# Attention loop: local probabilities turned first, compressed ones last, behind all scores

### What does this kernel compute?

```python
cs = jnp.einsum('bhsd,bcd->bhsc', q, ck) * scale
cs = jnp.where(cmask, cs, -1000000000.0)
sink_s = jnp.einsum('bhsd,hd->bhs', q, sink_k) * scale
attn = jax.nn.softmax(jnp.concatenate([cs, sink_s[..., None]], axis=-1), axis=-1)
ctx_c = jnp.einsum('bhsc,bcd->bhsd', attn[..., :C], cv) + attn[..., C:] * sink_v[None, :, None, :]
...
ls = jnp.einsum('bhsd,bhtd->bhst', q, lk) * scale
lattn = jax.nn.softmax(jnp.where(lmask, ls, -1000000000.0), axis=-1)
ctx_l = jnp.einsum('bhst,bhtd->bhsd', lattn, lv)
merged = 0.5 * (ctx_c + ctx_l)
out = merged.transpose(0, 2, 1, 3).reshape(B, S, NH * HD) @ Wo + bo
```

### What was edited?

The order of the three blocks becomes 0, 1, 2, all behind the four heads' scores. The context starts with the local products, and the compressed product stands behind them, ahead of the product with the low part. On VectorE the low part of the compressed probabilities (`low_probs`) waits for the third copy instead of the first, and the split of the next input tile (`low_h`) goes ahead of it.

```diff
-        t_order = (2, 0, 1)
+        t_order = (0, 1, 2)
...
                 def turn_probs(u, parts, nxt2=True):
-                    if parts[0] == 2:
-                        pe.wait_ge(s["ent_prob"], u + 1)
-                    else:
-                        pe.wait_ge(s["prob_ready"], u + 1)
-                        pe.wait_ge(s["prob_own"], u + 1)
-                    if nxt2 and parts[0] != 2:
+                    pe.wait_ge(s["prob_ready"], u + 1)
+                    pe.wait_ge(s["prob_own"], u + 1)
+                    if nxt2:
                         pe.wait_ge(s["qk_biased"], u + 3)
                     for c in parts:
+                        if c == 2:
+                            pe.wait_ge(s["ent_prob"], u + 1)
...
                 def context(u, nxt2=True):
                     pe.wait_ge(s["v_out"], u + 1)
-                    pe.wait_ge(s["p_ready"], 3 * u + 1)
...
-                    t.matmul(psum[:, V_BANK, :], cvs[0], ent[0], start=True, stop=True)
+                    for c in range(2):
+                        pe.wait_ge(s["p_ready"], 3 * u + 1 + c)
+                        for h in range(HG):
+                            t.matmul(psum[:, V_BANK, h * P:(h + 1) * P], v_ring[:, slot_of_v(u, c), h * HD:(h + 1) * HD], probT[:, c, h, :],
+                                     start=(c == 0 and h == 0), stop=True, skip_group_check=True)
+                    pe.wait_ge(s["p_ready"], 3 * u + 3)
+                    t.matmul(psum[:, V_BANK, :], cvs[0], ent[0], start=False, stop=True, skip_group_check=True)
                     if not paired(u):
                         t.matmul(psum[:, V_BANK, :], cvs[1], ent[0], start=False, stop=True, skip_group_check=True)
-                    for c in range(2):
-                        pe.wait_ge(s["p_ready"], 3 * u + 2 + c)
-                        for h in range(HG):
-                            t.matmul(psum[:, V_BANK, h * P:(h + 1) * P], v_ring[:, slot_of_v(u, c), h * HD:(h + 1) * HD], probT[:, c, h, :],
-                                     start=False, stop=True, skip_group_check=True)
                     pe.wait_ge(s["p_low"], u + 1)
...
                 def step(u, prev=True, nxt=True, nxt2=True, weights=True, outs=True):
-                    score(u, range(HG - 1))
+                    score(u, range(HG))
                     if prev:
-                        turn_probs(u - 1, t_order[:1], nxt)
-                    score(u, (HG - 1,))
-                    if prev:
-                        turn_probs(u - 1, t_order[1:], nxt)
+                        turn_probs(u - 1, t_order, nxt)
                         context(u - 1, nxt)
...
                 sink_shares()
-                turn_probs(NU - 1, t_order[:1], False)
                 pe.wait_ge(s["sink_sum"], 1)
-                turn_probs(NU - 1, t_order[1:], False)
+                turn_probs(NU - 1, t_order, False)
...
                 def low_probs(u):
-                    dve.wait_ge(s["p_ready"], 3 * u + 1)
+                    dve.wait_ge(s["p_ready"], 3 * u + 3)
...
                         rotate_add(u + 1)
+                    if nxt2:
+                        low_h(u + 2)
                     if prev:
                         low_probs(u - 1)
-                    if nxt2:
-                        low_h(u + 2)
```

### Where does the old version spend its time?

How to read it: one execution, slowest core, us unless ns; L and a number is a source line. 1 busy time by engine, 2 the same in 40 slices (tenths; PEclk the granted TensorE clock), 3 DMA queues, 4 the chain that set the end, 5 groups by cost and what they waited for, 6 DMA issues and landing times. The chain is left out here.

```text
span 1287.4 us, 24383 instructions
## 1 busy us (share of the span) xinstructions
PE 1170.2 (91%) x7501; PEld 1016.8 (79%) x7501; DVE 957.3 (74%) x2580; ACT 892.0 (69%) x3221; POOL 520.4 (40%) x424
## 2 busy tenths in 40 slices
PE   4979999999999999999999999997569997899990
PEld 3868888888888888888888888886358876789880
DVE  7467787878787887878787777783986557777773
ACT  3468999899989998998989898884223335444440
POOL 3123343434343433433333333330307753566661
PEclk8779999999999999999999999999699999899995
DMA  7062111111111111111101000000105548577778
GB/s 257 1 186 65 37 30 36 31 36 39 27 39 30 37 30 37 30 36 33 34 12 63 2 2 1 1 2 10 72 1 176 174 151 246 88 125 122 122 110 277
DMA packets 74031, 90.32 MB, mean 70 GB/s; under 512 B 14577, under 2 KB 66002, under 8 KB 73554
## 3 DMA queue, kind: packets, MB, share of 16 engines
q1 hardware_dynamic: 58738, 67.37, 17.2%
q0 software_dynamic: 14448, 19.31, 9.0%
q10 hardware_dynamic: 720, 2.10, 0.4%
HBM read 65.25 MB, written 40.66 MB: 82 GB/s over the span
## 5 line engine op out<-in xcount | busy, mean ns | idle before, releaser
L653 ACT ACTIVATE prob<-psum,nmx,rstd_q 128x256 f32<-128x256 f32 (+16 forms) x512 | 243.1, 521 | 0.0
L1122 POOL TENSOR_TENSOR prob<-prob,inv 128x512 f32<-128x512 f32 x64 | 86.8, 1356 | 288.1 <-DVE inv L860 288.1
L1126 POOL TENSOR_TENSOR rstd<-ms_eps,half_const 128x4 f32<-128x4 f32 x64 | 88.3, 1380 | 191.0 <-DVE ms_eps L818 191.0
L417 PE MATMUL psum<-w_split,h_now 128*128 128x512 f32 x384 | 159.6, 416 | 4.2 <-DVE h_now L919 4.2
L1628 POOL DMA_INDIRECT acc<-y_out,xs_t x79 | 123.7, 1566 | 86.6 <-DVE y_out L1880 58.2
L419 PE MATMUL psum<-w_split,h_now 128*128 128x512 f32 x384 | 153.9, 401 | 0.0
L418 PE MATMUL psum<-w_split,h_now 128*128 128x512 f32 x384 | 153.2, 399 | 0.0
L632 ACT ACTIVATE squares<-qk_tok 128x128 f32<-128x128 f32 x512 | 152.1, 304 | 0.7 <-DVE qk_tok L811 0.4
L477 PEld LDWEIGHTS psum<-probT,v_ring 128*128 128x128 f32 x1024 | 119.1, 191 | 16.2 <-ACT probT L675 16.2
L477 PE MATMUL psum<-probT,v_ring 128*128 128x128 f32 x1024 | 128.8, 279 | 0.1
L653 ACT ACTIVATION_READ_ACCUMULATOR prob<-psum,nmx,rstd_q 128x1 f32 x512 | 121.9, 238 | 0.0
(11 more groups left out here) (313 smaller groups left out, 3597.6 us busy)
## 6 DMA issues: line engine op xcount, KB each, us to landing
xs<-in_pads SPq DMA_DIRECT2D x45, 273.0 KB, 3.5
xs_t<-xs SPq DMA_DIRECT2D x79, 136.5 KB, 2.6
w_stage<-in_w_groups SPq DMA_DIRECT2D x48, 96.0 KB, 1.9
acc<-in_pads SPq DMA_DIRECT2D x2, 2176.0 KB, 14.8
w_ex<-in_w_ex SPq DMA_DIRECT2D x9, 480.0 KB, 9.3
stage<-in_w_ex SPq DMA_DIRECT2D x7, 608.0 KB, 4.8
sh_raw<-in_w_sh SPq DMA_DIRECT2D x1, 2304.0 KB, 8.3
x_acc<-in_x SPq DMA_DIRECT2D x2, 1024.0 KB, 7.1
```

Of the source, the lines that this page charges most:

```text
L417: t.matmul(out, lhs[1], rhs[0], start=start, stop=free, skip_group_check=free)
L653: ins = a.activation(prob[:, h, lo + to:hi + to], psum[:, SC_BANK + h, lo:hi], ACT.Exp, bias=nmx[:, c, h:h + 1], scale=rstd_q[:, h:h + 1], ...
L1122: g.tensor_tensor(prob[:, heads, at], prob[:, heads, at], bc(inv[:, 0, heads], 2, 2 * P), ALU.mult).then_inc(s["prob_ready"], 1)
L1126: g.tensor_tensor(rstd[:, 0, :], ms_eps[:, 0, :], half_const[:, 0:HG], ALU.pow).then_inc(s["rstd_ready"], 1)
```

### How long did it take before?

| what | value |
|---|---|
| median of 3 runs | 1288.84 us (1286.38 to 1289.68) |
| the profiled execution's own time | 1289.22 us |
| its span in the profile | 1287.4 us |
| mean granted TensorE clock | 0.958 |
| TensorE matmul busy | 1170.2 us, 91% of the span |
| VectorE busy | 957.3 us, 74% |
| ScalarE busy | 892.0 us, 69% |
| GpSimd busy | 520.4 us, 40% |
| of 125 us of the loop (500 to 625): TensorE | 124.97 us, clock 1.00 |
| of the same: ScalarE, VectorE, GpSimd | 113.90, 100.75, 47.26 us |

### What was predicted before the run?

TensorE was taken to set the attention loop's pace. A gain of 0.2 us in each of 28 narrow steps, 5.6 us, and next to nothing in 36 wide ones stood behind the forecast of 1283.5 us, between 1275 and 1291.

### Faster or slower?

Run time went up by 0.8%.

| | kernel before | changed kernel |
|---|---|---|
| median | 1286.38 us (1282.01 to 1289.68, 5 runs) | 1297.32 us (1294.61 to 1298.17, 5 runs) |
| ratio | | 1.008 (95%: 1.0057 to 1.0102) |
| span of the profiled execution | 1287.4 us | 1292.8 us |

What follows compares the result with a forecast made beforehand.

Steps and rivals of the forecast that it cites:

- a gain of 0.2 us in each of 28 narrow steps: Attention loop, tiles 0 to 6 of four groups: the first local block turned sooner, 5.6 us less in all.
- nothing in 36 wide ones: Steps with many compressed entries: next to nothing gained, as the second compressed product already fills TensorE's wait.
- a slip on VectorE: The low part of the compressed probabilities waits for the third copy: maxima and context's low part about 0.65 us later.
- the room ahead of the output product: Wide step: low part ended at 474.11, its reader started at 474.88; after the slip 0.1 us is left.
- the other side: If VectorE slips 0.9 us, 36 wide steps lose 0.2 us, narrow gain is eaten: about 1296 us; slower 0.15.
- TensorE's wait for the first local copy: Before the first local product, behind ScalarE's copy: 15.9 us over 63 steps, 0.32 us in a narrow step.
- The step of about 12.2 us: Length the prediction gave one step of the attention loop, with TensorE at work practically without a break.

### Why was the prediction wrong?

The prediction was 1283.5 us, faster, from 1275 to 1291; measured were 1297.32, against 1286.38 before. It added up a gain of 0.2 us in each of 28 narrow steps (few compressed entries), nothing in 36 wide ones, and a slip on VectorE that TensorE would just not feel.

**The main cause.** On VectorE the low part of the compressed probabilities was made to wait for ScalarE's third copy (of the turned compressed block), and what follows it in VectorE's order slipped. The next instruction, the 128x64 subtraction that makes the low part of the output weights, reads two operands from SBUF; it stands in 48 of the loop's 64 steps. Before, it ran just ahead of GpSimd's multiplication of the keys and took 0.22 us; after, it fell inside that multiplication in 45 of 48 steps, and one of the two held the other up: the subtraction took up to 1.10 us (mean 0.54), or the multiplication 1.45 to 1.71 us instead of 1.04. Where the subtraction grew, the low part of the context came later, and TensorE waited for it ahead of the output product in 29 steps (3 before). None of these is among the 14 in which the multiplication grew: there the rotated keys came later, and in step 44, for example, TensorE began to turn them 0.31 us behind the start of its last compressed product, 0.23 without the collision. With that subtraction put ahead of the waiting instruction and nothing else changed, steps 1 to 62 of the loop (from VectorE's reciprocal of the softmax sums in one to that in the other, counted from 0) took 771.73 us instead of the changed kernel's 777.58, and the kernel 1288.33 us, where the kernel before took 1286.86 on the same chip. With the subtraction left in its place but one operand taken from PSUM (a value that is not the kernel's, so that only the loop's time counts), the steps took 771.70 us, and it never lasted over 0.217 us. Before, they had taken 771.59 us. And VectorE's part of the change alone, put on the kernel before with TensorE's order as it was, brought the collision too: 778.39 us for the steps, 1292.26 for the kernel. So the collision costs these steps 5.9 us, and VectorE's part brings it.

The Trainium skill describes this conflict on the page "SBUF — State Buffer", section "Who interferes with whom": a VectorE instruction with two SBUF inputs contends with a GpSimd instruction that reads SBUF, and one with at most one SBUF input, outside VectorE's two-port modes, does not. The trace agrees on both: 0.77 us with two SBUF operands, and 0.21 with one at the same place.

**The step that failed: VectorE's slip, with the collision put at nothing.** The prediction put the slip at about 0.65 us and the room ahead of the output product in a wide step at 0.1 us more than that, and named a slip of 0.9 us as the strongest way to a slower kernel, with 1296 us. In a wide step with 120 entries the slip was 1.07 us (2.74 instead of 1.67 from the rotated sum to the own-entry mask), and 0.55 of it is the subtraction's growth from 0.22 to 0.77 us. With the operand from PSUM, where nothing collides, the same stretch took 2.13 us (462.22 to 464.35): the wait alone makes VectorE slip by 0.46 us, less than was allowed for, and the loop then loses 0.1 us. So the allowance for the wait was large enough, and what was missing is the subtraction's growth. That the 1296 us of the other side lie near the measured time is luck in good part: the slip did pass 0.9 us, but by the subtraction's growth and not by the wait. The prediction moved the instructions at the lengths that they had at their old places. The row of GpSimd's multiplication was among those it read, but only for when the keys are ready, not for what would now run beside it.

**The gain was mis-sized too.** TensorE's wait for the first local copy was to go, and did: 15.9 us of it, in 63 steps, are gone from the waits. But that was not worth the 5.6 us forecast. The last steps of the loop show it, since they have no subtraction to collide with, and so does the kernel with the subtraction ahead: periods from reciprocal to reciprocal, in us,

| step | before | changed | subtraction ahead | VectorE's half alone |
|---|---|---|---|---|
| 36, narrow, with the subtraction | 12.50 | 12.49 | 12.39 | 12.59 |
| 52, narrow, without | 12.51 | 12.40 | 12.40 | 12.51 |
| 44, wide, with | 12.87 | 13.16 | 12.96 | 13.16 |
| 58, wide, without | 12.77 | 12.90 | 12.89 | 12.77 |

Without the collision the new order wins 0.11 us in these narrow steps, where 0.2 was expected, and loses 0.09 to 0.13 in these wide ones, where nothing was. Over steps 1 to 62 that comes to 0.14 us lost. In the wide step the two compressed products had already filled the wait, so there was nothing to win. What the order costs there lies between the first transposition and the first local product: in a wide step of the kernel with the subtraction ahead, twelve transpositions and the gap behind them take 1.36 us (466.20 to 467.56); before, the four of the compressed block and the eight of the local ones held 0.44 and 0.79 (468.12 to 468.56 and 469.21 to 470.00), 1.23 in all. A narrow step loses 0.14 us in the same place (1.37 instead of 1.23 in step 36), and its two compressed products, the first of which had covered part of the wait, hold 0.54 us of TensorE instead of 0.79: 0.25 less 0.14 leaves the 0.11. The forecast of 0.2 had the first of these terms but not the second. (The step of about 12.2 us that the prediction read is short, too: the mean of steps 1 to 62 before is 12.65 us. Its sum does not use it.)

**The last step was left out of the sum.** There TensorE has nothing else to do, and the old order turned the compressed block while GpSimd still normalised. From the last reciprocal to the output product it took 7.00 us before, 6.99 with VectorE's half alone, 7.53 with the new order and the subtraction ahead, and 9.02 in the changed kernel. So about 0.5 us is the order's. The rest, 1.5 us, is TensorE's clock in that execution, as the stages of the two kernels show (stretch, its length, busy times of the engines, granted clock, DMA share and GB/s); first the changed kernel, then the one with the subtraction ahead:

```profile
895.50:898.70 3.20, 3.20 (x19) 3.20 (x17) 0.69 (x1) 0.84 (x2) 0.00 (x0) 0.52 0.02 5
```

```profile
888.50:891.80 3.30, 2.69 (x20) 2.21 (x19) 0.69 (x1) 1.37 (x3) 0.00 (x0) 1.00 0.00 0
```

The sixteen local products took 3.39 us at a granted clock of 0.52, about 1.2 GHz, and 2.02 us at 1.00, 2.4 GHz. TensorE had been idle for 2.3 us ahead of its transpositions in both. The kernel with one operand from PSUM, which has the new order and no collision, had the same idle time and took 8.91 us, at a granted clock of 0.68 over its transpositions (881.80 to 886.20). In the two kernels with the old order TensorE was idle for 1.36 and 1.35 us, and the clock stayed at 1.00 there. So the low clock came in two of three executions with the new order and in neither with the old one; that the longer idle time brings it was not shown.

**The sum.** Loop 6.0 us and last step 2.0 us make 8.0 of the 10.9 us between the medians; the interval of the ratio reaches from 7.3 to 13.1 us (0.57% and 1.02% of 1286.38), so this may be all of it. The changed kernel's parts are read from the shortest of its five executions (1294.61 us, 2.7 under their median), so the others may hold more; where the remaining 3 us lie was not shown. For the kernel with the subtraction ahead the same sum gives 0.14 and 0.53, 0.7 us, and 1.5 were measured, with an interval of 0.1 us less to 4.6 more. For VectorE's half alone it gives 6.8, and 5.4 were measured, with 3.6 to 8.8. So the collision is shown for the loop's 5.9 us, and the rest is in part open.

### What carries over to other kernels?

When a change delays one instruction of an engine, look at what the other engines run at the new times of everything behind it, not only at the waits: an instruction keeps the length that the profile shows only in the company that it had there. Here a short VectorE instruction on two SBUF operands and a long GpSimd instruction on SBUF held each other up; putting the short one ahead of a wait instead of behind it gave back 5.9 us of the loop, and so did taking one operand from PSUM. And a wait that stands once per step need not be worth its sum: here 15.9 us of waits went, and without the collision the loop was no shorter.

### What was not expected of the hardware?

- The time in which one of the two holds the other up is shown as busy time, not as idle time: the 128x64 subtraction "took" 0.77 us, and the 128x512 multiplication 1.45 us, with no wait listed at either. VectorE's busy time rose by 15.1 us and GpSimd's by 7.0 us without any more work; those sums give the collision away before any timeline does.
- Which of the two gives way does not follow from the recorded starts. In 31 steps the subtraction waited until 0.08 us after the multiplication, and in 14 the multiplication ended 0.90 us after the subtraction, though it was recorded as started 0.34 to 0.60 us earlier than it. The Trainium skill, page "SBUF — State Buffer", section "🔬 SBUF: two separate sides", says that whichever starts first gets the shared ports for its whole instruction; the trace agrees in that the one held up ends a fixed time behind the other (0.08 or 0.90 us), wherever the two overlap, but the order of the records does not tell which it is in those 14 steps.
- The steps of the loop repeat from execution to execution to a few hundredths of a microsecond: two kernels that differ only in how they avoid the collision took 771.73 and 771.70 us for the same 61 steps. The first step, which waits for a transfer, took 15.34 us in the profiled execution before and 12.68 in the changed kernel's.
